# Graph attention on one core: the weighing in two halves around the mask matmuls, row scores in pairs on 64-row halves of TensorE, and loads issued a chunk ahead

## The edit

- `weigh` is done in two halves of 250 columns: the first is put between the second `tile_score` and the first `tile_mask`, the second stays after the second `tile_mask`.
- Two row scores are made as a pair: each is a matmul on 64 rows of the array, one on the upper half with `q_sb`, one on the lower half with a new `q_low`, into two banks of the ring. A row score adds four products of parts now, a tile score seven (`K_PART` and the loads of `q_sb` and `q_low` are laid out for that).
- `NEXT_ROWS` gives 2 row scores to the first tile, then 4 to most tiles, 6 to three of them, and none to the last; the turn of the row maxima moves from the end of the last tile but one into the last tile.
- The shift goes from SBUF to `diag` in three DMAs and no longer by way of DRAM.
- Queries have three buffers and are loaded two chunks ahead; the nodes of the next graph are loaded a chunk ahead, and their projections are spread over tiles 2 to 17 of a chunk in place of its last three.
- The adjacency comes in halves of a row block (`adj_in` is half as large), and `pen` is made half by half.
- At the start, the first graph's nodes lie in buffers of their own (borrowed from `v_sb`, `probs`, `k_sb`), all loaded at once; ScalarE issues the first adjacency loads and half of the first key loads, and the values are projected after all queries and keys.

```diff
@@ -20,11 +20,13 @@
...
-Q_PART = (0, 1, 2, 0, 1, 2, 0, 1)
-K_PART = (0, 0, 0, 1, 1, 1, 2, 2)
+K_PART = (0, 0, 1, 2, 0, 0, 1, 1)
 VW = 32
-NEXT_ROWS = (0,) + (5, 4) * 9 + (5, 5, 5) + (0,) * 2
+NEXT_ROWS = (2,) + ((4,) * 6 + (6,)) * 3 + (4,) + (0,)
...
-        q_sb = sb("q_sb", [128, 2, HEADS, SPAN + 8], bf16)
+        q_sb = sb("q_sb", [128, 3, HEADS, SPAN + 8], bf16)
+        q_low = sb("q_low", [128, 3, HEADS, SPAN + 8], bf16)
...
-        adj_in = sb("adj_in", [ROWS, 2, N])
+        adj_in = sb("adj_in", [ROWS, 2, N // 2])
...
-        xT = sb("xT", [F, 2, SPAN])
-        parts = sb("parts", [128, 2, 3, SPAN], bf16)
+        xT = sb("xT", [F, SPAN])
+        parts = sb("parts", [128, 3, SPAN], bf16)
...
+        VISITS = {"X": (2, 10), "Q": (5, 13), "V": (7, 17)}
...
-                    if t == TILES - 2 and chunk + 1 < ALL_CHUNKS:
+                    if t == TILES - 1 and chunk + 1 < ALL_CHUNKS:
                         yield "max", chunk + 1, 0
-                    if t >= TILES - 3:
-                        for b, s in steps_in(chunk):
-                            yield "XQV"[t - (TILES - 3)], b, s
+                    for n, (b, s) in enumerate(steps_in(chunk)):
+                        for kind in "XQV":
+                            if t == VISITS[kind][n]:
+                                yield kind, b, s
...
+        def load_adj(engine, i):
+            row, half = divmod(i, 2)
+            if i >= 2:
+                engine.wait_ge(pen_ready, i - 1)
+            for lo, hi in ((0, 112), (112, ROWS)):
+                engine.dma_start(adj_in[lo:hi, half, :],
+                                 adj_rows[row * ROWS + lo:row * ROWS + hi, half * (N // 2):(half + 1) * (N // 2)]
+                                 ).then_inc(adj_loaded[half], 16)
...
         def _(sp):
...
             def load_q(chunk):
                 b, c = divmod(chunk, CHUNKS)
-                if chunk >= 2:
-                    sp.wait_ge(tile_scores, (chunk - 1) * TILES * 2)
-                for lo, rows in ((0, 48), (48, 48), (96, 32)):
-                    sp.dma_start(q_sb[lo:lo + rows, chunk % 2, :, 0:SPAN],
-                                 qk_rows[b * 2 * HEADS * HEAD_ROWS:(b * 2 + 1) * HEADS * HEAD_ROWS,
-                                         c * SPAN:(c + 1) * SPAN]
-                                 .rearrange("(h r) n -> r h n", h=HEADS)[0:rows, :, :]
-                                 ).then_inc(q_loaded[chunk % 2], 16)
...
+                if chunk >= 3:
+                    sp.wait_ge(tile_scores, (chunk - 2) * TILES * 2)
+                queries = qk_rows[b * 2 * HEADS * HEAD_ROWS:(b * 2 + 1) * HEADS * HEAD_ROWS,
+                                  c * SPAN:(c + 1) * SPAN].rearrange("(h r) n -> r h n", h=HEADS)
+                for lo, first, rows in ((0, 0, 32), (32, 0, 16), (48, 0, 16), (64, 32, 16), (96, 16, 32)):
+                    sp.dma_start(q_sb[lo:lo + rows, chunk % 3, :, 0:SPAN], queries[first:first + rows, :, :]
+                                 ).then_inc(q_loaded[chunk % 3], 16)
+                for lo in (64, 96):
+                    sp.dma_start(q_low[lo:lo + 32, chunk % 3, :, 0:SPAN], queries[0:32, :, :]
+                                 ).then_inc(q_loaded[chunk % 3], 16)
...
             def move_shift(chunk):
                 a = chunk % 2
                 sp.wait_ge(shift_step, (chunk + 1) * SHIFT_STEPS)
-                sp.dma_start(shift_dram[a, :, :].rearrange("k (g p) -> g k p", p=ROWS), shift_parts[:, a, :, :]
-                             ).then_inc(shift_stored, 16)
-                sp.wait_ge(shift_stored, (chunk + 1) * 16)
                 if chunk >= 2:
                     sp.wait_ge(tile_masked, (chunk - 1) * TILES * 2)
-                sp.dma_start(diag[ROWS:128, a, :, :, :].rearrange("k r h p -> k (r h p)"), shift_dram[a, :, :]
-                             ).then_inc(shift_loaded[a], 16)
-            load_step(0, 0)
+                for k in range(3):
+                    sp.dma_start(diag[ROWS + k:ROWS + k + 1, a, :, :, :].rearrange("k r h p -> k (r h) p"),
+                                 shift_parts[:, a, k, :]).then_inc(shift_loaded[a], 16)
...
-                if s + 2 < STEPS:
-                    load_step(0, s + 2)
                 store_parts(0, s)
-                if s == 2:
-                    load_adj(0)
-                    load_adj(1)
...
             for chunk in range(ALL_CHUNKS):
                 b, c = divmod(chunk, CHUNKS)
+                if chunk + 2 < ALL_CHUNKS:
+                    load_q(chunk + 2)
                 if chunk + 1 < ALL_CHUNKS:
-                    load_q(chunk + 1)
-                    load_adj((chunk + 1) * BLOCKS + 2)
-                    load_adj((chunk + 1) * BLOCKS + 3)
-                if chunk >= 1:
-                    for step in steps_in(chunk - 1):
-                        store_parts(*step)
-                if c == 3 and b + 1 < B:
-                    parts_all_stored(b + 1)
-                    for h in range(HEADS):
-                        load_k(b + 1, h)
-                for step in steps_in(chunk):
-                    load_step(*step)
+                    for i in range(2, 2 * BLOCKS):
+                        load_adj(sp, (chunk + 1) * 2 * BLOCKS + i)
                 if chunk >= 1:
                     store_out(chunk - 1)
                 if chunk + 1 < ALL_CHUNKS:
                     load_x(chunk + 1)
+                for step in steps_in(chunk):
+                    store_parts(*step)
+                if c == 3 and b + 1 < B:
+                    parts_all_stored(b + 1)
+                    for h in range(HEADS):
+                        load_k(sp, b + 1, h)
                 if chunk + 2 < ALL_CHUNKS:
-                    load_adj((chunk + 2) * BLOCKS)
-                    load_adj((chunk + 2) * BLOCKS + 1)
+                    for i in range(2):
+                        load_adj(sp, (chunk + 2) * 2 * BLOCKS + i)
                 if chunk + 1 < ALL_CHUNKS:
+                    for step in steps_in(chunk + 1):
+                        load_step(*step)
                     move_shift(chunk + 1)
...
             def penalty(i):
-                chunk, r = divmod(i, BLOCKS)
-                pool.wait_ge(adj_loaded[i % 2], (i // 2 + 1) * 32)
+                row, half = divmod(i, 2)
+                chunk, r = divmod(row, BLOCKS)
+                pool.wait_ge(adj_loaded[half], (row + 1) * 32)
                 if chunk >= 2:
                     pool.wait_ge(tile_masked, (chunk - 1) * TILES * 2)
                     pool.wait_ge(row_emptied, SLOT["row", chunk - 2, SLOTS - 1] + 1)
-                pool.tensor_scalar(pen[0:ROWS, chunk % 2, r, 0:N], adj_in[:, i % 2, :], -1.0, PENALTY,
-                                   ALU.add, ALU.mult).then_inc(pen_ready, 1)
+                pool.tensor_scalar(pen[0:ROWS, chunk % 2, r, half * (N // 2):(half + 1) * (N // 2)],
+                                   adj_in[:, half, :], -1.0, PENALTY, ALU.add, ALU.mult).then_inc(pen_ready, 1)
...
-            def row_score(chunk, i):
+            def row_pair(chunk, i):
                 r, h, g = row_of(chunk, i)
                 b = chunk // CHUNKS
                 n = SLOT["row", chunk, i]
                 if r == 0 and g == 0:
                     if h == 0:
-                        pe.wait_ge(q_loaded[chunk % 2], (chunk // 2 + 1) * 48)
+                        pe.wait_ge(q_loaded[chunk % 3], (chunk // 3 + 1) * 112)
                     if chunk % CHUNKS == 0:
                         pe.wait_ge(k_loaded[b % 2][h], (b // 2 + 1) * 128)
-                ring_free(n)
-                pe.matmul(row_ps[n % RING][:, 0:SPAN], q_sb[:, chunk % 2, h, r * ROWS:r * ROWS + WIDE],
-                          k_sb[:, b % 2, h, g * SPAN:(g + 1) * SPAN], start=True, stop=True
-                          ).then_inc(row_filled, 1)
+                ring_free(n + 1)
+                cols = slice(r * ROWS, r * ROWS + ROWS)
+                pe.matmul(row_ps[n % RING][0:ROWS, 0:SPAN], q_sb[0:64, chunk % 3, h, cols],
+                          k_sb[0:64, b % 2, h, g * SPAN:(g + 1) * SPAN], start=True, stop=True,
+                          tile_position=(0, 0)).then_inc(row_filled, 1)
+                pe.matmul(row_ps[(n + 1) % RING][0:ROWS, 0:SPAN], q_low[64:128, chunk % 3, h, cols],
+                          k_sb[64:128, b % 2, h, (g + 1) * SPAN:(g + 2) * SPAN], start=True, stop=True,
+                          tile_position=(64, 0)).then_inc(row_filled, 1)
...
-            def weigh(chunk, t):
+            HALF = SPAN // 2
+            def weigh(chunk, t, half):
                 b = chunk // CHUNKS
                 quad = chunk * TILES + t
                 if t == 0 and chunk % CHUNKS == 0:
@@ -648,11 +708,13 @@
                 if t == 0 and chunk >= 1:
                     pe.wait_ge(sums_copied, chunk)
                 pe.wait_ge(tile_exp, 2 * quad + 2)
+                cols = slice(half * HALF, (half + 1) * HALF)
                 for h in range(HEADS):
```

(174 more changed lines are left out.)

48 lines of the change are left out of this document (28 added, 20 removed).

## What the kernel has to compute

```python
# x (8, 3000, 64), adj (8, 3000, 3000) of zeros and ones; 4 heads of 16
feats   = einsum('bnf,hfo->bhno', x, kernel)
f_self  = einsum('bnf,hfd->hbnd', x, attention_kernel)
f_other = einsum('bnf,hfd->hbdn', x, attention_kernel_2)
scores  = einsum('hbnd,hbdm->hbnm', f_self, f_other)
masked  = adj * scores
masked  = where(masked >= 0, masked, 0.2 * masked) / sqrt(16)
masked  = masked + where(adj == 0, -1e9, 0)
attn    = softmax(masked, axis=-1) * where(adj == 0, 0, 1)
node    = relu(einsum('bhnm,bhmo->bhno', attn, feats) + bias)
out     = layernorm(x + node)          # heads side by side: 64 features
```

## Where the time went without the edit

| | before |
|---|---|
| median of 3 runs | 5031.85 us (5028.84 to 5035.64) |
| the profiled execution | 5030.39 us, span 5028.6 us |
| PE busy | 4745.6 us (94%) |
| ACT busy | 4281.7 us (85%) |
| DVE busy | 3155.3 us (63%) |
| POOL busy | 906.7 us (18%) |
| chain that ended last | PE 74%, ACT 19%, issue 5% |
| row maxima on DVE (L470), 4608 of them | 676 ns, and 83 ns to read the result |
| idle of DVE before L470 | 1408.5 us |
| TensorE's granted clock | 0.998 |

### Its profile

How to read it: one execution, slowest core, us unless ns; L and a number is a source line. 1 busy time by engine, 2 the same in 40 slices (tenths; PEclk the granted TensorE clock), 3 DMA queues, 4 the chain that set the end, 5 groups by cost and what they waited for, 6 DMA issues and landing times.

```text
span 5028.6 us, 96097 instructions
## 1 busy us (share of the span) xinstructions
PE 4745.6 (94%) x37776; PEld 2110.2 (42%) x37776; DVE 3155.3 (63%) x10272; ACT 4281.7 (85%) x4689; POOL 906.7 (18%) x734
## 2 busy tenths in 40 slices
PE   5999999999999999999999999999999999999997
PEld 1344444444444444444444444444444444444443
DVE  4666666666566666666666666666666666666660
ACT  0788888888888898888888888888888888898888
POOL 4021112111211111111211121112111221111110
PEclk9999999999999999999999999999999999999999
DMA  5233323252323423323333252323432234222310
GB/s 127 57 96 85 85 55 87 70 112 55 81 68 89 86 68 73 83 70 86 83 72 75 63 114 55 83 64 78 100 81 57 72 93 94 62 71 68 81 31 3
DMA packets 162094, 381.56 MB, mean 76 GB/s; under 512 B 90392, under 2 KB 133400, under 8 KB 137640
## 3 DMA queue, kind: packets, MB, share of 16 engines
q1 hardware_dynamic: 161640, 375.40, 31.6%
HBM read 350.19 MB, written 25.15 MB: 75 GB/s over the span
## 4 chain that ended last, share of the span: by engine, by line
PE 74%; ACT 19%; issue 5%; DVE 1%; DMA 1%; SPq 1%; POOL 0%; POOLq 0%; DVEq 0%; ACTq 0%
PE sums_ps L652 22%; PE tile L636 20%; ACT tile L407 19%; PE tile L625 17%; PE row L606 12%; PE row L585 1%; DVE unread L470 1%; PE row L592 1%; PE row L663 1%; PE row L577 0%; DMA x_prep<-in_x 0%; DMA adj_in<-in_adj 0%; SPq L228 0%; PE row L615 0%; DMA q_sb<-qk_parts 0%
## 5 line engine op out<-in xcount | busy, mean ns | idle before, releaser
L470 DVE CUSTOM_DVE_ANT_0 unread<-row,pen 125x500 bf16<-125x500 f32 x4608 | 2868.5, 676 | 1408.5 <-PE row L606 1381.3
L407 ACT ACTIVATE tile<-tile 125x1000 f32<-125x1000 f32 x2304 | 2171.7, 986 | 725.3 <-PE tile L625 725.1
L415 ACT ACTIVATE probs<-tile 125x1000 f32<-125x1000 f32 x2304 | 2198.5, 1018 | 4.9 <-PE tile L636 4.8
L636 PE MATMUL tile<-diag,pen 128*128 128x125 bf16 x18432 | 1440.5, 220 | 207.8 <-ACT tile L407 151.2
L606 PE MATMUL row<-k_sb,q_sb 128*128 128x500 bf16 x4608 | 1489.4, 378 | 34.7 <-DVE block_max L470 17.7
L636 PEld LDWEIGHTS tile<-diag,pen 128*128 128x128 bf16 x18432 | 1047.9, 98 | 1059.0 <-ACT tile L407 996.6
L625 PE MATMUL tile<-q_sb,k_sb 128*128 128x500 bf16 x4608 | 1332.5, 376 | 0.3 <-ACT probs L415 0.3
L652 PE MATMUL sums_ps<-probs,v_sb 125*32 125x500 f32 x9216 | 1206.5, 596 | 0.2 <-ACT probs L415 0.2
L625 PEld LDWEIGHTS tile<-q_sb,k_sb 128*128 128x128 bf16 x4608 | 362.7, 97 | 1114.5 <-ACT probs L415 844.3
L340 POOL TENSOR_SCALAR pen<-adj_in 125x3000 bf16<-125x3000 f32 x192 | 516.6, 2691 | 1618.1 <-PE tile L636 1424.4
L606 PEld LDWEIGHTS row<-k_sb,q_sb 128*128 128x128 bf16 x4608 | 451.3, 98 | 449.7 <-DVE block_max L470 62.7
(11 more groups left out here) (42 smaller groups left out, 671.7 us busy)
## 6 DMA issues: line engine op xcount, KB each, us to landing
adj_in<-in_adj SPq DMA_DIRECT2D x192, 1312.5 KB
adj_in<-in_adj SPq DMA_DIRECT2D x192, 152.3 KB
k_sb<-qk_parts SPq DMA_DIRECT2D x256, 93.8 KB, 5.3
qk_parts<-parts SPq DMA_DIRECT2D x144, 125.0 KB
q_sb<-qk_parts SPq DMA_DIRECT2D x96, 187.5 KB, 3.3
x_prep<-in_x SPq DMA_DIRECT2D x48, 125.0 KB
q_sb<-qk_parts SPq DMA_DIRECT2D x48, 125.0 KB, 3.5
x_in<-in_x SPq DMA_DIRECT2D x48, 125.0 KB
```

Of the source, the lines that this page charges most:

```text
L407: act.activation(tile_ps[t % 2][0:ROWS, :, 0:SPAN], tile_ps[t % 2][0:ROWS, :, 0:SPAN], ACT.Prelu, scale=1.0 / SLOPE, alpha=SLOPE).then_inc ...
L415: act.activation(probs[0:ROWS, quad % 2, 2 * half:2 * half + 2, :], tile_ps[t % 2][0:ROWS, :, 0:SPAN], ACT.Exp, scale=SLOPE / ATT ** 0.5). ...
L470: dve.tensor_tensor_reduce(out=unread[:, n % RING, :], in0=row_ps[n % RING][0:ROWS, 0:SPAN], in1=pen[0:ROWS, chunk % 2, r, g * SPAN:(g + 1 ...
L636: last = pe.matmul(tile_ps[half][:, e, r * ROWS:(r + 1) * ROWS], pen[:, chunk % 2, r, t * ROWS:t * ROWS + WIDE], diag[:, chunk % 2, r, 2 * ...
```

## Forecast, written ahead of the run

The prediction took ScalarE to bound a tile at about 3.70 us once its wait for scores was gone. Its sum was 5032 - 472 (wait) + 70 (six-row tiles) + 20 (projections) - 20 (loads) = 4630 us, range 4500 to 4800.

## Timing with the edit

Change in run time: +1.0%.

The changed kernel takes 5081.88 us (5080.85 to 5084.81), the kernel before 5032.16 us beside it: slower by 1.0%, ratio 1.010 (95% interval 1.0082 to 1.0117). The profiled execution has a span of 5080.5 us at a granted clock of 0.999.

What follows compares the result with a forecast made beforehand.

Steps and rivals of the forecast that it cites:

- the whole weighing held up the next scores: On TensorE after the second mask group: the weighing delays the next scores by 0.98 us, part of ScalarE's 0.41 us wait.
- half of it can leave that chain: Half of the weighing moved ahead of the masks: 0.41 to 0.48 us leave the chain, about ScalarE's whole wait.
- a tile would then go at ScalarE's pace: Per tile: about 3.70 us in place of 4.11, saving 0.41 us in each of 1152 tiles, 472 us.
- 0.39 us of waiting at the second mask: TensorE's wait for the leaky ReLU before the change, claimed as time into which the other half falls.
- it matters little whether the pairs overlap: Row-score pairs on TensorE: claimed to sit off the chain, so overlap matters little; no size given.
- six-row tiles would lose 70 us: In 144 tiles the second pair waits for VectorE to empty a bank, delaying the second mask some 0.5 us each.
- the earlier loads would save 20 us at the start: Before the first tile: earlier loads may shorten the 146 us there by about 20 us.
- projections would cost 20 us more than before: Projections between tiles hit a TensorE with little slack: perhaps 20 us more than they cost today.
- The strongest way to end slower: Six array-shape changes a tile, ring blocking pairs ahead of masks: over 0.6 us a tile, about 5100 us; slower given 0.04.

## Afterwards

### Why the prediction was wrong

The kernel became slower because TensorE took over from ScalarE as the limit, and because three tiles a chunk hold a wait of TensorE for VectorE. Two numbers show it. An ordinary tile, with four row scores, takes 4.00 us, all of it TensorE's work, where 4.11 us was needed before and 3.70 us was forecast. And with the three pairs of the tiles that make six row scores spread over the tile, and nothing else altered, the kernel takes 4949.74 us in place of 5081.88: what the order of the pairs cost, 132 us, turns a gain of 1.6% into a loss of 1.0%. The change to the loads and to the shift's DMAs was not undone by itself; the first tiles of a chunk, where TensorE waits for the shift, are 24 us longer in all.

**That the whole weighing held up the next scores, and that half of it can leave that chain: right.** With the weighing put back whole the changed kernel takes 5217.26 us, 135 us more, and tiles of 4.12 us. In the last chunk, where no row scores are made, the tile fell from 4.11 to 3.70 us, which is the forecast pace of ScalarE, and went back to 4.11 with the weighing whole.

**That a tile would then go at ScalarE's pace, a gain of 472 us: this step failed.** It took TensorE's waits for ScalarE as room for what was moved, and did not add up TensorE's own work; the changes of the array's shape stood at nothing in its sum. Each time TensorE goes from the full array to another shape and back, it loses about 0.25 us; such a way out and back is called a trip here. The first half of the weighing shows it: a half takes 0.56 us, not half of 0.98 (0.07 us more for each half, 0.14 in all), and the mask group behind it 0.56 us, not the 0.45 it takes behind full-array row scores (0.11 more). The halves cost only because they stand apart: side by side behind the masks they take 0.98 us together, as the whole did. For a pair of row scores the trip costs the same: 0.35 us where a single matmul is 0.21, and 0.11 us in the step behind it. Before there was one such trip a tile, now there are four: three more, 0.75 us a tile. Without them the 4.00 us would be about 3.25, less than ScalarE's 3.70; that is an estimate from these steps.

The sum: with the row scores on the full array a tile is 3.92 us of TensorE's work with two trips, so with one it is 3.92 - 0.25 = 3.67 us, against the 4.11 us of the tile before. So TensorE had 0.44 us of room in a tile of 4.11 us and 0.03 in one of 3.70; before, with five row scores, its work was 3.88 us. Two trips more for the pairs cost 0.50 us and their overlap gives back 2 times 0.21 us: 3.92 + 0.50 - 0.42 = 4.00 us. The error is 4.00 - 3.70 = 0.30 us a tile, about 338 us over the 1128 tiles of the 47 chunks that make row scores.

The forecast had looked at the room, and read 0.39 us of waiting at the second mask. That was the idle time of the weight loads (PEld). The matmuls in the timeline of before stand closer:

```profile
2509.44 0.37 PE L606 MATMUL row<-k_sb,q_sb 128*128 128x500 bf16 x1
...
2509.88 0.62 PE L636 MATMUL tile<-diag,pen 128*128 128x125 bf16 x8
```

From the row score to the mask 0.44 us pass, of which the row score alone needs 0.21, so TensorE itself waited for 0.23 us.

The Trainium skill, "TensorEngine Tiling (Array Packing)", section "Key Properties", says that changing the tiling mode, and not merely the tile, drains TensorE. The trace agrees, with 0.25 us for a trip out and back.

**That it matters little whether the pairs overlap, as they sit off the chain: wrong.** With TensorE full everything it does is on the chain. The pairs do overlap (with both matmuls of a pair put on the same half of the array a tile takes 0.42 us more, and the kernel 5513.43 us), and they still lose: made on the full array in the same places, the row scores leave 3.92 us a tile and 4990.79 us, 91 us less than the change. At 500 columns the overlap saves 0.21 us a pair and the trip costs 0.25.

**That six-row tiles would lose 70 us: right in kind, wrong in size.** The forecast gave 0.5 us each in 144 tiles; they are 141, since the last chunk makes no row scores, and take 5.20 us against 4.00. With the pairs spread the third costs 0.25 us (4.25 us a tile), and right behind the second it would need at least the 0.21 us of one more matmul in the same shape, so the wait is about 0.95 us, 134 us in all. From the second pair's start to the third's 1.13 us pass: the pair's 0.35, then VectorE's maximum (0.67) and its hand-over.

**That the earlier loads would save 20 us at the start: not so.** The first leaky ReLU started at 148.0 us, before at 145.6.

**That projections would cost 20 us more than before: less.** The tiles that hold them exceed the other tiles of their kind by 104 us in all, before by 99.

**Not foreseen:** the first tile of a chunk takes 4.56 us, before 4.11. TensorE waits there for the shift, 22.8 us in 47 waits; the row maxima are now turned a tile later. That the later turn is the cause is read from the trace and was not tried alone.

The sum again, from the forecast of 4630 us: 338 us for the pace of a tile, 0.70 us times 141 or 99 us for the six-row tiles, 22 us at the start, give 5089 us; 5081.88 were measured. The strongest way to end slower that the forecast named is the one that came about: six changes of shape at over 0.6 us a tile, with the ring blocking pairs ahead of masks, about 5100 us. The tile has eight changes, six more than before, at 0.75 us. The forecast named the mechanism, left it out of its sum, and gave ending slower a chance of 0.04.

What the halving is worth by itself was measured on the kernel before: 4998.94 us, 0.6% faster. There TensorE and ScalarE wait for each other in turn in the tiles of five row scores: three row scores and half of the weighing stand ahead of the first mask group, so the exponentials start late and the next tile's second scores wait for them (4.30 us a tile, where TensorE's own work is 4.13).

### What to carry to other kernels

When a change takes a wait away from one engine by moving work on another, add up the second engine's own work for a tile, with the changes of array shape in it, before giving the first engine's pace as the new time. Group small shapes on TensorE: halves of the weighing side by side cost 0.01 us a tile, apart 0.25 us. By the same numbers two pairs in a row, without a wait between them, would take 0.25 + 2 times 0.21 = 0.67 us where four row scores on the full array take 0.84; that is an estimate, and no run made it. A burst of producers into a short ring, placed ahead of work that the chain needs, turns the consumer's time into the chain's; spread over the tile the same work was free of it (5.20 against 4.25 us a tile).

### What the runs showed of the hardware

- A trip of TensorE from the full array to 64-row halves or 32-column strips and back takes about 0.25 us: 0.14 us in the step that goes there, 0.11 us in the step that comes back. At such a change the weight load starts 0.002 to 0.004 us ahead of its matmul (median); between 500-column matmuls on the full array it starts 0.21 us ahead.
- Two matmuls of 64 rows by 500 columns on the two halves of the array run side by side: the second adds 0.00 us to the chain, and 0.21 us when it is put on the same half.
- Sixteen fp32 matmuls of 250 columns in 32-column strips, one after the other, take 0.98 us, as eight of 500 columns do, though they come with twice as many weight loads.
